# A macaron block on one Trainium2 core: other orders in the first and last feed-forward steps

## The chip, the cores and the metric

The kernel runs on one core of a Trainium2 chip, as one program. The time of a run is the device time in microseconds; a version's time is the median of its runs. The five engines of a core are called here as in the profile: PE (TensorE: matmuls), ACT (ScalarE: functions and copies), DVE (VectorE: elementwise work and reductions), POOL (GpSimd: elementwise work beside DVE) and SP (SyncE: it issues the transfers). Each engine works through its own list of instructions in order, and semaphores say when one may start.

## What is computed

For 8 sequences of 512 tokens with 128 features, three residual stages follow each other:

```python
x = x + 0.5 * ffn(layernorm(x))        # FFN1
x = x + mamba(layernorm(x))
x = x + 0.5 * ffn(layernorm(x))        # FFN2, with the same weights

def ffn(x):                            # x: tokens x 128
    logits = x @ router_w + router_b   # 8 experts
    gates = softmax over the two largest logits, 0 for the others
    routed = sum over e of gates[:, e] * (silu(x @ w1[e]) * (x @ w3[e])) @ w2[e]
    shared = sum of two more experts, without gates
    return routed + shared
```

The ten experts have 64 hidden features each. `mamba` is a state-space block: a projection, a short convolution, a chunked scan and an output projection.

## The kernel before, in words

A stage handles one sequence per *step*. The first and the last steps of a stage are written out by hand and the six between run in a loop (`run_middle`); what stands in each engine's list, and in which order, is set by hand in `scalar_program`, `vector_program` and `tensor_program`, and for the loop by the functions called `step`. The experts go in five *chunks* of two: chunk 0 is the two shared ones, chunks 1 to 4 are gated. Written as name(sequence, chunk), with `last` = 7, the parts of a feed-forward step are:

- `up_gate`, `up_value` on PE: x times w1 and times w3, three matmuls each of 128x512 (a product is split into high and low parts, lines L65, L66, L67), into two PSUM banks; `up` is both. Two pairs of banks alternate, so an up waits for the product of the chunk two before it.
- `silu` on ACT (L424): Silu of the first bank. `gated` on DVE (L473): the second bank times the chunk's gate lines; it has to wait for these to land. `product` on DVE (L482): the two results multiplied, the hidden h.
- `high_part` on ACT (L434) and `low_part` on POOL (L394): h split in two. For the very last chunk `last_low` on DVE (L505) makes the low part, after POOL's for chunk 3.
- `down` on PE: three matmuls with w2, summed over the five chunks in one bank; then `out_copy` on ACT (L439), `back` on PE (four transposes, L554) and `residual` on DVE (L499), which adds to X. For FFN2 SP then stores the sequence.
- The gates of the next sequence are made on the way: `scaled` (ACT, L144) applies the norm to a tile of 128 tokens, `x_turn` (PE, L272) turns the four tiles, `x_high` (ACT) and `x_low` (DVE, L283) split them, `router` (PE, L291 and L292) makes the logits, and class `Gates` works through 17 small operations on DVE: `largest`, `equal`, `order`, `first_of`, `mark`, `remove`, `largest` again, `distance` (L205), then from `equal` to `mark` (L196) for the second expert; `denominator` waits for one power on POOL (`softmax_power`, L302), which waits for `distance`. `join` (L227) writes the gates.
- `gates_turn` (PE, L554) turns the gates, `gates_out` (ACT, L417) copies them out, and SP issues four transfers that spread one gate line each over a chunk's rows (`ffn_gate<-ffn_gT`).

In the first step of each stage there is no earlier work to hide those transfers behind, so PE spreads the gate lines of chunks 1 to 3 with a matmul (`first_spread`, L568), DVE multiplies first without the gate (`first_product`, L488) and then with it (`first_gated`, L494).

In the last step of FFN1, mamba's weights are prepared between the parts (`weights.turn_x`, `scalar_dt`, `vector_dt`, ...), and mamba begins: `norm_m.scaled` makes mamba's four tiles of sequence 0 on ACT, and `m.x_turn` (PE, L1621) turns them into a bank that product(7,3) must have left, a wait that stands in the code as

```python
f1.bank_free(last, 3)
m.x_turn(0, 0, ffn1.PG[0])
f1.up(last, 1, 4)
```

Its own `x_high` and `x_low` follow, on ACT (L1207) and DVE (L1324). `m.x_turn` also waits for all four tiles.

Of the kernel before, what the change touches and what calls it, by code (L numbers as in the profile page):

```python
# [69 lines left out]
def run_middle(engine, step):  # L70

    with engine.Fori(0, B // 2 - 1) as k:
        step(k * 2 + 1, 1)
        step(k * 2 + 2, 0)
# [1873 lines left out]
def scalar_program(act, ffn1, mamba, ffn2, loading, weights, signals):  # L1948
    f1, m, f2 = ffn1.scalar(act), mamba.scalar(act), ffn2.scalar(act)
    norm1, norm_m, norm2 = ffn1.norm, mamba.norm, ffn2.norm  # L1950
    last = B - 1

    ffn1.begin_scalar(act)
    loading.scalar_loads(act)
    loading.scalar_table(act)
    signals.start(act, signals.scalar)
    loading.scalar_router(act)
    loading.scalar_gate(act)
    ffn1.routing.x_high(act, 0, 0, ffn1.PT)
    loading.scalar_value(act)  # L1960
    norm1.scaled(act, 1, 1)
    f1.silu(0, 0, 0)
    loading.scalar_half(act)
    loading.scalar_down(act)
    f1.first_silu(1)
    ffn1.routing.x_high(act, 1, 1, ffn1.PT)
    f1.first_silu(2)
    f1.gates_out(0, 0)
    f1.high_part(0, 0)
    f1.first_silu(3)  # L1970
    f1.high_part(0, 1)
    f1.high_part(0, 2)
    f1.silu(0, 0, 4)
    norm1.scaled(act, 2, 0, [0, 1])
    f1.high_part(0, 3)
    norm1.scaled(act, 2, 0, [2, 3])
    weights.scalar_taps(act)
    run_middle(act, f1.step)


    f1.silu(last, 1, 0)
    f1.gates_out(last, 1)
    f1.high_part(last - 1, 4)
    weights.scalar_bc(act)
    f1.silu(last, 1, 1)
    f1.high_part(last, 0)
    weights.scalar_x(act)
    f1.silu(last, 1, 2)
    f1.out_copy(last - 1)
    norm_m.scaled(act, 0, 0)  # L1990
    f1.high_part(last, 1)
    weights.scalar_dt(act)
    f1.silu(last, 1, 3)
    f1.high_part(last, 2)
    m.x_high(0, 0, ffn1.PG[0])
    f1.silu(last, 1, 4)
    norm_m.scaled(act, 1, 1, [0, 1])
    f1.high_part(last, 3)
    norm_m.scaled(act, 1, 1, [2, 3])
    f1.high_part(last, 4)  # L2000

    m.dt_exp(0)
    weights.scalar_rate(act)
    m.taps_copy(0, ffn1.PG[0])
    m.x_out(0, ffn1.PU[0])
    f1.out_copy(last)
    act.wait_ge(weights.own_skip, 2)
    m.x_skip(0)
    m.x_high(1, 1)
    m.bc_out(0)  # L2010
    weights.scalar_z(act)
    m.dt_exp(1)
    m.decays(0, 0)
    m.carries(0)
    m.cleared()
    m.spread_x(0, [0, 1])
    norm_m.scaled(act, 2, 0, [0, 1])
    m.exps(0)
    m.spread_x(0, [2, 3])
    norm_m.scaled(act, 2, 0, [2, 3])  # L2020
    m.taps_copy(1)
    m.states(0)
    ffn2.begin_scalar(act)
    run_middle(act, m.step)


    m.decays(last, 1)
    m.carries(last)
    m.states_copy(last - 1)
    m.exps(last)  # L2030
    norm2.scaled(act, 0, 0)
    m.x_out(last)
    m.y_copy(last - 1)
    ffn2.routing.x_high(act, 0, 0, mamba.decay_bank)
    m.bc_out(last)
    m.x_skip(last)
    m.spread_x(last)
    norm2.scaled(act, 1, 1)
    m.states_copy(last)

    f2.silu(0, 0, 0)
    m.y_copy(last)
    f2.first_silu(1)
    ffn2.routing.x_high(act, 1, 1, ffn2.PT)
    f2.gates_out(0, 0)
    f2.high_part(0, 0)
    f2.first_silu(2)
    f2.high_part(0, 1)
    f2.first_silu(3)
    f2.high_part(0, 2)  # L2050
    norm2.scaled(act, 2, 0, [0, 1])
    f2.silu(0, 0, 4)
    f2.high_part(0, 3)
    norm2.scaled(act, 2, 0, [2, 3])
    run_middle(act, f2.step)

    f2.silu(last, 1, 0)
    f2.gates_out(last, 1)
    f2.high_part(last - 1, 4)
    f2.silu(last, 1, 1)  # L2060
    f2.high_part(last, 0)
    f2.silu(last, 1, 2)
    f2.high_part(last, 1)
    f2.out_copy(last - 1)
    f2.silu(last, 1, 3)
    f2.high_part(last, 2)
    f2.silu(last, 1, 4)
    f2.high_part(last, 3)
    f2.high_part(last, 4)
    f2.out_copy(last)  # L2070


def vector_program(dve, ffn1, mamba, ffn2, loading, weights, signals, constant_columns):
    f1, m, f2 = ffn1.vector(dve), mamba.vector(dve), ffn2.vector(dve)
    norm1, norm_m, norm2 = ffn1.norm, mamba.norm, ffn2.norm
    last = B - 1
# [53 lines left out]
    f1.first_product(3)  # L2130
    g.order()
    g.first_of()
    f1.first_gated(3)
    g.mark(0)
    g.remove()
    g.largest(1)
    g.distance()
    g.equal(1)
    g.order()
    g.first_of()  # L2140
    g.mark(1)
    g.denominator()
    g.weights()
    g.place()
    g.join()
    weights.vector_skip(dve)
    run_middle(dve, f1.step)


# [12 lines left out]
    weights.vector_x(dve)  # L2162
    f1.gated(last, 1, 2)
    f1.product(last, 1, 2)
    weights.vector_dt(dve)
    weights.vector_raw(dve)
    f1.gated(last, 1, 3)
    f1.residual(last - 1)
    f1.product(last, 1, 3)
    m.x_low(0, 0, ffn1.PG[0])  # L2170
    f1.gated(last, 1, 4)
    f1.product(last, 1, 4)
# [95 lines left out]
    g.first_of()  # L2268
    g.mark(0)
    g.remove()  # L2270
    f2.first_gated(3)
    g.largest(1)
    g.distance()
    g.equal(1)
    g.order()
    g.first_of()
# [10 lines left out]
    for c in (1, 2):  # L2287
        f2.gated(last, 1, c)
        f2.product(last, 1, c)
    f2.gated(last, 1, 3)  # L2290
    f2.residual(last - 1)
    f2.product(last, 1, 3)
    f2.gated(last, 1, 4)
    f2.product(last, 1, 4)
    f2.last_low(last)
    f2.residual(last)

# [1 line left out]
def tensor_program(pe, ffn1, mamba, ffn2, loading, weights, signals):  # L2299
    f1, m, f2 = ffn1.tensor(pe), mamba.tensor(pe), ffn2.tensor(pe)  # L2300
    r1, r2 = ffn1.routing, ffn2.routing
    last = B - 1
# [134 lines left out]
    f2.down(0, 1)  # L2437
    run_middle(pe, f2.step)

    f2.up(last, 1, 0)  # L2440
    f2.gates_turn(last, 1)
    f2.down(last - 1, 2)
    f2.up(last, 1, 1)
    f2.down(last - 1, 3)
# [1 line left out]
    f2.up_value(last, 1, 2)  # L2446
    f2.down(last - 1, 4)
    f2.up(last, 1, 3)
    f2.back(last - 1)
    f2.down(last, 0)  # L2450
    f2.up(last, 1, 4)
    f2.down(last, 1)
    for c in (2, 3, 4):
        f2.down(last, c)
# [3 lines left out]
def program(nc, ins, out):  # L2458
    with ExitStack() as ctx:
# [11 lines left out]
        with nc.Block() as block:  # L2471
# [19 lines left out]
            @block.scalar  # L2491
            def _(act):
                scalar_program(act, ffn1, mamba, ffn2, loading, weights, signals)

            @block.vector
            def _(dve):
                vector_program(dve, ffn1, mamba, ffn2, loading, weights, signals, norms + routings)

            @block.tensor
            def _(pe):  # L2500
                tensor_program(pe, ffn1, mamba, ffn2, loading, weights, signals)
# [15 lines left out]
```

## Time and profile before

| | |
|---|---|
| median of 3 runs | 395.38 us |
| lowest and highest run | 395.15 and 396.52 us |
| the profiled execution | 393.94 us |
| its span, first to last instruction | 392.1 us |
| PE busy | 373.4 us (95%), 2517 matmuls |
| DVE, ACT, POOL busy | 317.6 us (81%), 279.3 us (71%), 228.7 us (58%) |
| chain that ended last | PE 21%, DVE 2%, issue 1%, POOL 1% |

The profile shows one execution. Busy time is the time in which an engine had an instruction at work; matmuls overlap each other, so PE's busy time is not its peak. In a timeline row the first number is the start in microseconds from the beginning of the span, the second the duration, and a bracket at the end says how long the engine stood idle just before and what ended that. The loop of FFN1 lies at about 26 to 109 us, mamba's steps at about 118 to 280, FFN2's loop from about 291 to 371.

### The profile page before, as it was taken

What the parts mean: (1) busy time and instruction counts of PE and PEld (TensorE: products, weight loads), DVE (VectorE), ACT (ScalarE), POOL (GpSimd) and SP (SyncE); (2) the same over time, 40 slices, a digit from 0 to 9 for tenths busy, and PEclk for the clock granted to TensorE, in tenths of its full rate; (3) what the DMA queues carried; (4) which work ended last, traced back from release to release, by engine and by line L of the source; (5) the groups of instructions that cost most, each with busy time, mean ns of one, the idle gap of its engine ahead of it and who ended that gap; (6) DMA issues with size and microseconds to landing.
All of it is one profiled execution on the core that took longest, in us unless ns stands there. A gap on an engine that the chain in (4) does not pass through costs nothing. (4 is left out here: it accounts for less than half of the span.)

```text
span 392.1 us, 9029 instructions
## 1 busy us (share of the span) xinstructions
PE 373.4 (95%) x2517; PEld 296.0 (75%) x2517; DVE 317.6 (81%) x1151; ACT 279.3 (71%) x584; POOL 228.7 (58%) x268
## 2 busy tenths in 40 slices
PE   7898999999997999999999999999999999999994
PEld 2566877787776776888888888888767877787872
DVE  6688898889887877787879687878698898889862
ACT  3766775677577797978788797989464676667652
POOL 5365667665755447636455656554265657665751
PEclk9999999999999999999999999999999999999999
DMA  9714224422440101100001010100004324532451
GB/s 206 200 28 109 42 66 107 109 47 60 107 109 0 29 5 24 28 9 23 20 7 27 0 27 0 27 0 2 9 20 107 86 79 107 134 88 72 111 129 54
DMA packets 24521, 23.67 MB, mean 60 GB/s; under 512 B 6440, under 2 KB 16688, under 8 KB 24496
## 3 DMA queue, kind: packets, MB, share of 16 engines
q1 hardware_dynamic: 24064, 23.30, 25.4%
q8 instruction: 10, 0.16, 0.2%
q10 hardware_dynamic: 432, 0.09, 0.1%
q14 instruction: 15, 0.12, 0.1%
HBM read 3.98 MB, written 2.10 MB: 16 GB/s over the span
## 5 line engine op out<-in xcount | busy, mean ns | idle before, releaser
L394 POOL TENSOR_TENSOR ffn_hl<-ffn_h,ffn_hh 128x512 fp32r<-128x512 f32 x78 | 100.7, 1290 | 57.1 <-ACT ffn_hh L434 56.5
L424 ACT ACTIVATE bank<-bank 128x512 f32<-128x512 f32 x58 | 33.7, 582 | 55.4 <-PE bank L67 55.3
L434 ACT ACTIVATE ffn_hh<-ffn_h 128x512 fp32r<-128x512 f32 x80 | 50.0, 625 | 3.3 <-DVE ffn_h L494 2.0
L473 DVE TENSOR_TENSOR ffn_pr<-ffn_gate,bank 128x512 f32<-128x512 f32 x58 | 39.8, 686 | 5.9 <-DMA ffn_gate<-ffn_gT 3.4
L1286 ACT ACTIVATE m_XB<-m_xdt 32x128 f32<-32x128 f32 x128 | 39.4, 307 | 3.1 <-DVE m_xdt L1486 1.7
L482 DVE TENSOR_TENSOR ffn_h<-ffn_pr,bank 128x512 f32<-128x512 f32 x58 | 39.8, 686 | 1.3
L65 PE MATMUL bank<-ffn_hh,wd_hi 128*128 128x512 f32 x80 | 35.6, 445 | 1.2 <-POOL ffn_hl L394 1.2
L65 PE MATMUL bank<-ffn_xh,wg_hi 128*128 128x512 f32 x80 | 35.3, 441 | 1.1 <-DVE ffn_h L482 1.0
L65 PE MATMUL bank<-ffn_xh,wu_hi 128*128 128x512 f32 x80 | 32.3, 404 | 0.0
L66 PE MATMUL bank<-ffn_hl,wd_hi 128*128 128x512 f32 x80 | 31.6, 396 | 0.0
L67 PE MATMUL bank<-ffn_xh,wu_lo 128*128 128x512 f32 x80 | 31.6, 395 | 0.0
L66 PE MATMUL bank<-ffn_xl,wg_hi 128*128 128x512 f32 x80 | 31.6, 394 | 0.0
L67 PE MATMUL bank<-ffn_xh,wg_lo 128*128 128x512 f32 x80 | 31.5, 394 | 0.0
L67 PE MATMUL bank<-ffn_hh,wd_lo 128*128 128x512 f32 x80 | 31.5, 394 | 0.0
L66 PE MATMUL bank<-ffn_xl,wu_hi 128*128 128x512 f32 x80 | 31.3, 391 | 0.0
L144 ACT ACTIVATE ffn_xn<-X,ffn_shift,ffn_rstd 128x128 f32 (+1 forms) x68 | 29.3, 484 | 1.6 <-POOL ffn_shift L127 1.5
L302 POOL TENSOR_TENSOR ffn_ed<-const,ffn_dm 128x4 f32<-128x4 f32 x16 | 16.6, 1038 | 18.0 <-DVE ffn_dm L205 17.9
L65 PEld LDWEIGHTS bank<-ffn_xh,wg_hi 128*128 128x128 f32 x80 | 15.0, 188 | 11.6 <-DVE ffn_h L482 7.7
L124 POOL TENSOR_TENSOR ffn_rstd<-ffn_ve,const 128x4 f32<-128x4 f32 x18 | 18.2, 1014 | 6.1 <-DVE ffn_ve L119 6.1
L1144 POOL TENSOR_TENSOR m_rstd<-m_ve,const 128x4 f32<-128x4 f32 x8 | 8.3, 1032 | 22.4 <-DVE m_ve L1438 22.4
L124 POOL TENSOR_TENSOR mamba_rstd<-mamba_ve,const 128x4 f32<-128x4 f32 x9 | 9.2, 1019 | 17.3 <-DVE mamba_ve L119 17.2
L65 PEld LDWEIGHTS bank<-ffn_xh,wu_hi 128*128 128x128 f32 x80 | 15.0, 188 | 3.8 <-issue 0.2
(265 smaller groups left out, 1082.8 us busy)
## 6 DMA issues: line engine op xcount, KB each, us to landing
ffn_gate<-ffn_gT SPq DMA_DIRECT2D x58, 256.0 KB, 4.1
X<-L_attn_u SPq DMA_DIRECT2D x8, 256.0 KB, 4.7
out<-X SPq DMA_DIRECT2D x8, 256.0 KB, 2.3
m_moved<-m_taps SPq DMA_DIRECT2D x8, 64.0 KB, 2.0
m_moved<-m_taps SPq DMA_DIRECT2D x8, 63.9 KB, 2.0
m_moved<-m_taps SPq DMA_DIRECT2D x8, 63.8 KB, 2.0
m_moved<-m_taps SPq DMA_DIRECT2D x8, 63.6 KB, 2.0
const<-constants SPq DMA_DIRECT2D x1, 454.0 KB
```

The lines of the kernel that those rows point to most:

```text
L65: pe.matmul(out, w_hi, x_hi, start=start, stop=False)
L66: pe.matmul(out, w_hi, x_lo, start=False, stop=False)
L67: return pe.matmul(out, w_lo, x_hi, start=False, stop=stop)
L124: pool.tensor_tensor(self.rstd[p][:, :], self.ve[p][:, :], self.mhalf, ALU.pow).then_inc(self.rstd_ready, 1)
L144: i = act.activation(self.xn[p][:, t:t + 1, :], self.x(s, t), ACT.Identity, bias=self.shift[p][:, t:t + 1], scale=self.rstd[p][:, t:t + 1])
L302: pool.tensor_tensor(self.ed[:, :, 0], self.R["euler"], self.dm[:, :], ALU.pow).then_inc(self.ed_ready, 1)
L394: pool.tensor_tensor(hl[c][:, :], h[c][:, :], hh[c][:, :], ALU.subtract).then_inc(self.hl_ready, 1)
L424: act.activation(out[:, :], self.PG[b][:, :], ACT.Silu).then_inc(self.sil_ready, 1)
L434: act.activation(hh[c][:, :], h[c][:, :], ACT.Copy).then_inc(self.hh_ready, 1)
L473: dve.tensor_tensor(pr[b][:, :], gate[c][:, :], PU[b][:, :], ALU.mult).then_inc(self.gated_ready, 1)
L482: dve.tensor_tensor(h[c][:, :], a[:, :], other[:, :], ALU.mult).then_inc(self.prod_ready, 1)
L1286: i = act.activation(dst, src, ACT.Copy)
```

## The change

Only orders change; each engine keeps the same operations, and the four tiles of one `scaled` are issued in two pairs. The first hunk is ACT's last step of FFN1, the second its last step of FFN2, the third to the sixth are DVE's (first step of FFN1, its last, first step of FFN2, its last), the last two PE's last step of FFN2.

```diff
@@ -1987,10 +1987,11 @@
     weights.scalar_x(act)
     f1.silu(last, 1, 2)
     f1.out_copy(last - 1)
-    norm_m.scaled(act, 0, 0)
+    norm_m.scaled(act, 0, 0, [0, 1])
+    f1.silu(last, 1, 3)
     f1.high_part(last, 1)
+    norm_m.scaled(act, 0, 0, [2, 3])
     weights.scalar_dt(act)
-    f1.silu(last, 1, 3)
     f1.high_part(last, 2)
     m.x_high(0, 0, ffn1.PG[0])
     f1.silu(last, 1, 4)
@@ -2054,8 +2055,8 @@
     norm2.scaled(act, 2, 0, [2, 3])
     run_middle(act, f2.step)
 
+    f2.gates_out(last, 1)
     f2.silu(last, 1, 0)
-    f2.gates_out(last, 1)
     f2.high_part(last - 1, 4)
     f2.silu(last, 1, 1)
     f2.high_part(last, 0)
@@ -2130,20 +2131,20 @@
     f1.first_product(3)
     g.order()
     g.first_of()
-    f1.first_gated(3)
     g.mark(0)
     g.remove()
     g.largest(1)
     g.distance()
+    f1.first_gated(3)
     g.equal(1)
     g.order()
     g.first_of()
     g.mark(1)
+    weights.vector_skip(dve)
     g.denominator()
     g.weights()
     g.place()
     g.join()
-    weights.vector_skip(dve)
     run_middle(dve, f1.step)
 
 
@@ -2162,11 +2163,11 @@
     weights.vector_x(dve)
     f1.gated(last, 1, 2)
     f1.product(last, 1, 2)
+    f1.gated(last, 1, 3)
+    f1.product(last, 1, 3)
     weights.vector_dt(dve)
     weights.vector_raw(dve)
-    f1.gated(last, 1, 3)
     f1.residual(last - 1)
-    f1.product(last, 1, 3)
     m.x_low(0, 0, ffn1.PG[0])
     f1.gated(last, 1, 4)
     f1.product(last, 1, 4)
@@ -2268,9 +2269,9 @@
     g.first_of()
     g.mark(0)
     g.remove()
-    f2.first_gated(3)
     g.largest(1)
     g.distance()
+    f2.first_gated(3)
     g.equal(1)
     g.order()
     g.first_of()
@@ -2287,11 +2288,10 @@
     for c in (1, 2):
         f2.gated(last, 1, c)
         f2.product(last, 1, c)
-    f2.gated(last, 1, 3)
+    for c in (3, 4):
+        f2.gated(last, 1, c)
+        f2.product(last, 1, c)
     f2.residual(last - 1)
-    f2.product(last, 1, 3)
-    f2.gated(last, 1, 4)
-    f2.product(last, 1, 4)
     f2.last_low(last)
     f2.residual(last)
 
@@ -2437,8 +2437,9 @@
     f2.down(0, 1)
     run_middle(pe, f2.step)
 
-    f2.up(last, 1, 0)
+    f2.up_gate(last, 1, 0)
     f2.gates_turn(last, 1)
+    f2.up_value(last, 1, 0)
     f2.down(last - 1, 2)
     f2.up(last, 1, 1)
     f2.down(last - 1, 3)
@@ -2446,9 +2447,9 @@
     f2.up_value(last, 1, 2)
     f2.down(last - 1, 4)
     f2.up(last, 1, 3)
+    f2.up(last, 1, 4)
     f2.back(last - 1)
     f2.down(last, 0)
-    f2.up(last, 1, 4)
     f2.down(last, 1)
     for c in (2, 3, 4):
         f2.down(last, c)
```

On ACT, the last step of FFN1, from silu(7,2) and the out_copy of sequence 6 (L439) to mamba's first x_high (L1207); L424 is silu(7,3), the first L434 high_part(7,1), L920 wdt's copy:

```order
 L424 ACTIVATE bank<-bank 128x512
 L439 ACTIVATE ffn_oT<-bank 128x512
-L144 ACTIVATE mamba_xn<-X,mamba_shift,mamba_rstd 128x128 x4
-L434 ACTIVATE ffn_hh<-ffn_h 128x512
+L144 ACTIVATE mamba_xn<-X,mamba_shift,mamba_rstd 128x128 x2
+L424 ACTIVATE bank<-bank 128x512
+L434 ACTIVATE ffn_hh<-ffn_h 128x512
+L144 ACTIVATE mamba_xn<-X,mamba_shift,mamba_rstd 128x128 x2
 L920 ACTIVATE wdt_parts<-bank 128x8
-L424 ACTIVATE bank<-bank 128x512
 L434 ACTIVATE ffn_hh<-ffn_h 128x512
 L1207 ACTIVATE m_xh<-bank 128x512
```

silu(7,3) has moved up past wdt's copy, high_part(7,1) and two of mamba's tiles.

On PE, the last step of FFN2, from up_value(7,3), which writes bank 3; `ffn_oT` is back(6), `ffn_hh0` down(7,0), banks 1 and 4 belong to up(7,4). Before:

```order
L65 MATMUL bank3<-ffn2_xh1,wu_hi 128x512
L66 MATMUL bank3<-ffn2_xl1,wu_hi 128x512
L67 MATMUL bank3<-ffn2_xh1,wu_lo 128x512
L554 MATMUL bank5<-const,ffn_oT 128x128 x4
L65 MATMUL bank2<-ffn_hh0,wd_hi 128x512
L66 MATMUL bank2<-ffn_hl0,wd_hi 128x512
L67 MATMUL bank2<-ffn_hh0,wd_lo 128x512
L65 MATMUL bank1<-ffn2_xh1,wg_hi 128x512
L66 MATMUL bank1<-ffn2_xl1,wg_hi 128x512
L67 MATMUL bank1<-ffn2_xh1,wg_lo 128x512
```

Now:

```order
L65 MATMUL bank3<-ffn2_xh1,wu_hi 128x512
L66 MATMUL bank3<-ffn2_xl1,wu_hi 128x512
L67 MATMUL bank3<-ffn2_xh1,wu_lo 128x512
L65 MATMUL bank1<-ffn2_xh1,wg_hi 128x512
L66 MATMUL bank1<-ffn2_xl1,wg_hi 128x512
L67 MATMUL bank1<-ffn2_xh1,wg_lo 128x512
L65 MATMUL bank4<-ffn2_xh1,wu_hi 128x512
L66 MATMUL bank4<-ffn2_xl1,wu_hi 128x512
L67 MATMUL bank4<-ffn2_xh1,wu_lo 128x512
L554 MATMUL bank5<-const,ffn_oT 128x128 x4
```

up(7,4), six matmuls, stands directly behind up(7,3); the transposes of back(6) and down(7,0) come after it.

On DVE, the first step of FFN2, in the gates of sequence 1; L494 is first_gated(3), L184 the second `largest`, L205 the `distance`:

```order
 L196 TENSOR_TENSOR ffn_one<-ffn_key,ffn_km 128x4x8
 L199 SCALAR_TENSOR_TENSOR ffn_lg<-ffn_one,ffn_lg 128x32
-L494 TENSOR_TENSOR ffn_h<-ffn_pr,bank 128x512
 L184 TENSOR_REDUCE ffn_top<-ffn_lg 128x4
 L205 TENSOR_TENSOR ffn_dm<-ffn_top 128x4
+L494 TENSOR_TENSOR ffn_h<-ffn_pr,bank 128x512
 L187 TENSOR_TENSOR ffn_eq<-ffn_lg,ffn_top 128x32
 L190 TENSOR_TENSOR ffn_key<-ffn_eq,const 128x32
```

first_gated(3) has moved behind two operations of the gates; in FFN1's first step it moves behind four.

## Rows read from the trace of the kernel before

**Rows 1.** Page, part 1: busy us (share of the span) and instructions of each engine.

```profile
PE 373.4 (95%) x2517; PEld 296.0 (75%) x2517; DVE 317.6 (81%) x1151; ACT 279.3 (71%) x584; POOL 228.7 (58%) x268
```

**Rows 2.** Timeline, PE, last step of FFN1: start us, us, instruction, [idle before <-releaser].

```profile
116.04 0.40 PE L67 MATMUL bank<-ffn_xh,wu_lo 128*128 128x512 f32 x1
...
120.16 0.66 PE L1621 MATMUL bank<-const,mamba_xn 128*128 128x128 f32 x4 [2.06 <-DVE ffn_h L482]
```

**Rows 3.** Timeline, ACT, last step of FFN1.

```profile
115.55 1.65 ACT L144 ACTIVATE mamba_xn<-X,mamba_shift,mamba_rstd 128x128 f32<-128x128 f32 x4 [0.18 <-POOL mamba_shift L127]
117.11 0.61 ACT L434 ACTIVATE ffn_hh<-ffn_h 128x512 fp32r<-128x512 f32 x1
117.63 0.15 ACT L920 ACTIVATE wdt_parts<-bank 128x8 fp32r<-128x8 f32 x1
117.69 0.58 ACT L424 ACTIVATE bank<-bank 128x512 f32<-128x512 f32 x1
...
120.86 0.60 ACT L1207 ACTIVATE m_xh<-bank 128x512 fp32r<-128x512 f32 x1 [2.04 <-PE bank L1621]
```

**Rows 4.** Timeline, DVE, last step of FFN1.

```profile
119.43 0.68 DVE L482 TENSOR_TENSOR ffn_h<-ffn_pr,bank 128x512 f32<-128x512 f32 x1
```

**Rows 5.** Timeline, PE, last step of FFN2.

```profile
372.79 0.60 PE L554 MATMUL bank<-const,gates 128*128 128x128 f32 x4
...
378.83 0.50 PE L65 MATMUL bank<-ffn_xh,wg_hi 128*128 128x512 f32 x1 [0.55 <-DVE ffn_h L482]
```

**Rows 6.** Timeline, ACT, last step of FFN2.

```profile
371.91 0.87 ACT L144 ACTIVATE ffn_xn<-X,ffn_shift,ffn_rstd 128x128 f32 x2
...
373.49 0.59 ACT L417 ACTIVATE ffn_gT<-bank 128x512 f32<-128x512 f32 x1
...
380.53 0.58 ACT L424 ACTIVATE bank<-bank 128x512 f32<-128x512 f32 x1 [0.61 <-PE bank L67]
...
383.06 0.58 ACT L424 ACTIVATE bank<-bank 128x512 f32<-128x512 f32 x1 [1.42 <-PE bank L67]
```

**Rows 7.** Timeline, DVE, last step of FFN2.

```profile
371.58 0.43 DVE L227 TENSOR_TENSOR gates<-ffn_placed 128x256 f32<-128x256 f32 x1
...
377.27 0.69 DVE L473 TENSOR_TENSOR ffn_pr<-ffn_gate,bank 128x512 f32<-128x512 f32 x1 [2.95 <-DMA ffn_gate<-ffn_gT]
...
385.63 0.69 DVE L505 TENSOR_TENSOR ffn_hl<-ffn_h,ffn_hh 128x512 fp32r<-128x512 f32 x1 [1.05 <-POOL ffn_hl L394]
```

**Rows 8.** Timeline, POOL, last step of FFN2.

```profile
384.26 1.26 POOL L394 TENSOR_TENSOR ffn_hl<-ffn_h,ffn_hh 128x512 fp32r<-128x512 f32 x1 [1.24 <-ACT ffn_hh L434]
```

**Rows 9.** Timeline, ACT, first step of FFN1.

```profile
26.53 0.63 ACT L434 ACTIVATE ffn_hh<-ffn_h 128x512 fp32r<-128x512 f32 x1 [0.42 <-DVE ffn_h L494]
...
31.10 0.58 ACT L424 ACTIVATE ffn_sil<-bank 128x512 f32<-128x512 f32 x1
```

**Rows 10.** Timeline, DVE, first step of FFN1.

```profile
25.81 0.69 DVE L494 TENSOR_TENSOR ffn_h<-ffn_pr,bank 128x512 f32<-128x512 f32 x1 [0.48 <-PE bank L568]
...
27.08 0.16 DVE L205 TENSOR_TENSOR ffn_dm<-bank,ffn_top 128x4 f32<-128x4 f32 x1
...
31.70 0.69 DVE L482 TENSOR_TENSOR ffn_h<-ffn_sil,bank 128x512 f32<-128x512 f32 x1
```

**Rows 11.** Timeline, PE, first step of FFN1.

```profile
33.82 0.28 PE L291 MATMUL bank<-rw_parts,ffn_xh 128*128 128x16 f32 x1 [0.39 <-DVE ffn_xl L283]
```

**Rows 12.** Timeline, DVE, first step of FFN2.

```profile
290.05 0.69 DVE L494 TENSOR_TENSOR ffn_h<-ffn_pr,bank 128x512 f32<-128x512 f32 x1
...
291.89 0.19 DVE L196 TENSOR_TENSOR ffn_one<-ffn_key,ffn_km 128x32 f32<-128x32 f32 x1
```

**Rows 13.** Line L205: form and count, duration ns min/median/max, first and last start.

```profile
L205 DVE TENSOR_TENSOR ffn_dm<-ffn_top x2: 138/293/448, 273.3 to 290.9; 128x4 f32<-128x4 f32 x2
```

**Rows 14.** Timeline, POOL, first step of FFN2.

```profile
289.96 1.32 POOL L394 TENSOR_TENSOR ffn_hl<-ffn_h,ffn_hh 128x512 fp32r<-128x512 f32 x1
291.39 1.04 POOL L302 TENSOR_TENSOR ffn_ed<-const,ffn_dm 128x4 f32<-128x4 f32 x1
```

## The prediction

> **What bounds the kernel now.** The page comes first: TensorE (PE) works 373.4 us, 95% of the span [rows 1]. The change adds and removes no arithmetic, so it can gain only where PE stands still, and lose only where it makes PE stand longer. So the timeline was read next, at the four places the change touches, and in each the bracket behind an instruction: who ended the idle time before it. The reader should see the following. In the last step of FFN1, PE stands 2.06 us before it turns mamba's first tiles, until product(7,3) is out [rows 2, 4]; that product needs a Silu which ScalarE (ACT) runs at 117.69, behind all four of mamba's tiles [rows 3]. In the last step of FFN2, PE stands 0.55 us before up(7,3) [rows 5], because VectorE (DVE) stood 2.95 us for the first gate line [rows 7]; after that the chain ends in Silu, high part, low part, and the last low part [rows 6 to 8]. In the two first steps PE waits for DVE's chain into the next sequence's low part [rows 9 to 11], and for the gates.
>
> **Part 1, last step of FFN1: Silu between mamba's tiles.** Before, ACT runs four tiles (115.55, 1.65 us), high_part(7,1), wdt's copy, and only then silu(7,3) [rows 3]. The last matmul that this Silu needs starts at 116.04 and takes 0.40 [rows 2], so its input is there at 116.44. New: two tiles until 116.42 (a pair takes 0.87 [rows 6]), silu(7,3) at 116.48 until 117.06, high_part(7,1) from about 116.97, tiles 2 and 3 from about 117.49 (it was 0.52 from one to the next [rows 3]) until 118.36. On DVE gated(7,3) no longer stands behind vector_dt, which waits for ACT's copy; it follows product(7,2), at about 116.73, and product(7,3) runs from about 117.54 to 118.23. PE's turn of mamba's first tiles waits for two things: that product (118.23; it was 120.12 [rows 4]) and all four tiles (118.36; it was 117.20). The tiles now come last, so the turn starts at 118.41 where it was 120.16 [rows 2]: **minus 1.75**.
>
> What is late next: wdt's copy on ACT moves from 117.63 to about 118.25, and DVE's vector_dt, vector_raw and residual(6) queue behind it and end at about 119.5, before mamba's x_low, which needs ACT's x_high (120.86 and 0.60 before [rows 3], ending at about 119.7 now). This cover is 0.2 us; were it gone, each 0.1 would cost 0.1. POOL's low_part(7,2) hardly moves, since POOL's three norm operations stand before it, but its user, down(7,2), comes behind several other products. No DMA is tied to this place. Everything in mamba starts from that turn, so I take the whole 1.75 as kept to the end. Bounds: PE cannot gain more than its 2.06 of idle; and one ACT instruction (about 0.5) could still come in between, so minus 1.3 at least.
>
> **Part 2, last step of FFN2.** (a) The gates are done on DVE at 371.58 + 0.43 = 372.01 [rows 7], and PE turns them at 372.79, after the whole up(7,0) [rows 5]. Between up_gate and up_value the turn comes 0.70 sooner, at 372.09 (three matmuls of 0.23 each). It has its gates 0.08 before; a miss there costs no more than that. ACT copies the turned gates at 373.49, after silu(7,0); in the other order it is free at 372.78 and starts at about 372.80 [rows 6], and SyncE's four gate DMAs, issued after it, come 0.69 sooner. silu(7,0) is then 0.44 later, and product(7,0), still before up(7,2) needs it. So gated(7,1) moves from 377.27 [rows 7] to about 376.58, product(7,1) ends at 378.09, and PE's idle 0.55 goes: up(7,3) starts at about 378.14 instead of 378.83 [rows 5]. The later lines move with the first, as they are issued behind it.
>
> (b) up(7,4) stands directly behind up(7,3), ahead of back(6) and down(7,0), four transposes and three matmuls, about 1.14. It waits for product(7,2): gated at 378.10, the product 0.82 behind and 0.69 long, so 379.61, which is where up(7,3) ends; it starts at about 379.70. Its Silu comes 1.70 after the start of the up, as silu(7,3) did (380.53 against 378.83 [rows 5, 6]): at 381.40, where it was 383.06 [rows 6], 1.66 sooner. From there the chain is as before: high_part(7,3), POOL's 1.26 for its low part (384.26 before [rows 8]; about 382.6 now), DVE's last_low (385.63 before [rows 7]; about 383.98), down(7,4), back, residual, store. **Minus 1.65.** Residual(6) stands behind product(7,4) now and ends at about 383.5, in time before last_low; the store of sequence 6 is later by some 1.7 us, still ahead of the last one. Bounds: without (a), (b) alone moves the Silu by 1.0; with both and no new wait, 1.75.
>
> **Part 3, first step of FFN1: the gate chain ahead of first_gated(3).** first_gated(3) ran at 25.81, held until then by its gate line [rows 10]. Now mark, remove, largest and distance come first. They stand 0.22 apart (the distance, their fourth, at 27.08 [rows 10]), now from 25.36, and first_gated(3) starts at about 26.12: 0.31 later. ACT's high_part(0,3) waited for it (26.53 [rows 9]), and ACT is the tight engine here: behind it stand two tiles, nine copies for mamba's weights, and then silu(1,0) at 31.10 [rows 9], whose product starts on DVE the moment it is out (31.70 [rows 10]); behind that come the statistics and the x_low for which PE waits at 33.82 [rows 11]. So the gates are sooner, by up to 0.6, but nothing can use it, since the chain to 33.82 runs through ACT, and that is 0.31 later: **plus 0.3**. vector_skip, some 0.5 us of DVE, moves ahead of the denominator, into time that ACT's chain covers. Bounds: nothing, to 0.45 if its copies wait for POOL.
>
> **Part 4, first step of FFN2: the same move.** Here first_gated(3) waited for nothing (290.05 [rows 12]). The distance, L205, took 448 ns in this step and 138 in the other one of its form [rows 13]; it began at 290.9 and ended at 291.3, and POOL's low part ran from 289.96 to 291.28 [rows 14]. So this DVE operation, with both inputs in SBUF, stood until POOL's low part was through. Moved up, it is issued at about 290.37 and still ends at 291.3, so POOL's softmax power starts when it did, at 291.39, and gains nothing; but first_gated(3) is now stuck behind it and runs from 291.23 to 291.92. equal to mark follow until about 292.68, past the 292.43 at which the power is ready [rows 14], so the denominator is 0.26 later than before, and with it the gates, DVE's next products and PE's next two waits: **plus 0.26**. Without the hold it would be minus 0.07. A longer hold is a rival.
>
> The Trainium skill (SBUF — State Buffer, "Who interferes with whom") says that a VectorE operation with two SBUF inputs and a GpSimd one that reads SBUF take an exclusive lock, for a whole instruction. L205's row agrees. The softmax power does not: L196, with two SBUF inputs, took its usual 0.19 at 291.89, inside the power's 291.39 to 292.43 [rows 12, 14].
>
> **Sum.** 0.3 - 1.75 + 0.26 - 1.65 = about -2.8 us. The profiled execution took 393.94 us (a span of 392.1 and 1.84 around it), so 391.1 there; the median of the runs is 395.38, 1.44 more, so **392.6** for the median. That is -0.7%; 0.5% (1.98 us) is about what a measurement of this kernel can tell from no change.
>
> **Rivals.**
> A. *The gate chains pay.* If neither ACT nor the hold binds, DVE's chain sets both first steps: minus 0.7 and minus 0.1 instead of plus 0.56, in all -4.2, 391.2. Against it: 31.10 + 0.58 is 31.68, and the product is at 31.70 [rows 9, 10].
>
> B. *The hold catches the mark too.* In FFN2's first step the mark starts at about 292.50, 0.16 before POOL's low part of chunk 3. If it falls behind, it stands until 293.93 and the gates are 0.87 later: in all -2.2, 393.2. For it: the margin is small. Against it: it starts first. By the skill's rule as written the power too would hold equal to mark, which leads to this case; L196's row speaks against that.
>
> C. *Slower.* The mamba loop falls into another rhythm. If in its seven steps a DVE operation on the chain met a POOL operation as L205 did, it could stand for up to a whole one, 1.3 us [rows 14]: seven times that is 9.1, in all +6.3, 401.7; from three steps on, the gain is gone. Against: nothing in the loop changes, and all of it starts from PE's turn.
>
> D. *A gain is absorbed.* Only one of parts 1 and 2 reaches the end, the other meets a wait I did not see: about -1.1, 394.3.
>
> **How the numbers follow.** Forecast 0.62, A 0.12, B 0.12, C 0.05, D 0.09. The forecast's own bounds (parts 1 and 2 at 1.3 to 2.06 and 1.0 to 1.75, parts 3 and 4 at 0 to 0.45 and -0.07 to 0.87, not all at one end) give 391.5 to 393.7; A reaches to 391.2, B lies inside, and half of D and the scatter of the medians (the three runs span 1.37) take the upper end to 394.2. Outside: C, half of D, tails. Faster by over 0.5% (below 393.4): 0.9 of the forecast, A, most of B: 0.74. Within 0.5%: 0.21. Slower by over 0.5%: 0.05.
>
> **What would show it.** Right: PE's turn of mamba's tiles starts some 0.4 us after down(7,0) instead of 2.06, released by ACT's tiles; in the tail gated(7,1) still waits for its DMA but PE's 0.55 is gone, and the last up's Silu comes about 1.6 us after the third's instead of 2.5. PE's wait for x_low in FFN1's first step grows from 0.39 to over 1.5, and L205 in FFN2's first step reads about 0.9 us. Wrong: L205 there at 0.14 to 0.2; the wait at 33.82 shorter or gone; a longer step of mamba's loop.

## The result, and the profile after

| | before | with the change |
|---|---|---|
| median of 22 runs each, compared with each other | 397.86 us | 394.09 us |
| lowest and highest | 393.83 and 401.11 us | 391.03 and 400.25 us |
| ratio, 95% interval | | 0.991, 0.9887 to 0.9932 |
| the profiled execution | 393.94 us | 394.13 us |
| its span and mean granted clock | 392.1 us, 0.999 | 392.3 us, 0.991 |
| PE busy in it | 373.4 us (95%) [rows 1] | 377.0 us (96%) |

The ratio leaves out runs more than 1.5% above the fastest run of the same kernel.

The change is faster, by 0.9%; -0.71% was forecast (392.6 against 395.38), just inside the interval. The absolute time, 394.09, lies 1.5 us above the forecast and just inside the range's upper end, because the base moved: before itself came to 397.86 in this comparison, not to the 395.38 of the three runs shown. Against that 395.38 the change is only 1.29 us lower, where 2.78 was forecast. Taken on 397.86, the ratio gives 394.3, a little past the range's end; taken on 395.38, it gives 391.8.

The two profiled executions have nearly the same span, though the change saved some 2.8 us in its own four places. To see this, each place is read against an instruction just ahead of it, since everything in the trace of after is displaced by what came before. First, rows of before that serve as such marks, from the timelines of PE: the second pair of spread matmuls in FFN1's first step, back(6) in FFN1's last one, and the routers of sequences 1 and 2 around FFN2's first step.

```profile
24.75 1.02 PE L568 MATMUL bank<-ffn_gT,spread_first 128*128 128x512 f32 x2
...
116.80 0.60 PE L554 MATMUL bank<-const,ffn_oT 128*128 128x128 f32 x4
...
284.44 0.17 PE L291 MATMUL bank<-rw_parts,ffn_xh 128*128 128x16 f32 x1
...
297.75 0.28 PE L291 MATMUL bank<-rw_parts,ffn_xh 128*128 128x16 f32 x1 [0.31 <-DVE ffn_xl L283]
```

**Last step of FFN1, after**, PE and DVE. The columns are as in [rows 2].

```profile
117.09 0.60 PE L554 MATMUL bank<-const,ffn_oT 128*128 128x128 f32 x4
118.79 0.63 PE L1621 MATMUL bank<-const,mamba_xn 128*128 128x128 f32 x4 [0.40 <-ACT mamba_xn L144]
...
117.83 0.69 DVE L482 TENSOR_TENSOR ffn_h<-ffn_pr,bank 128x512 f32<-128x512 f32 x1
...
120.09 0.69 DVE L1324 TENSOR_TENSOR m_xl<-bank,m_xh 128x512 fp32r<-128x512 f32 x1 [0.25 <-ACT m_xh L1207]
```

PE's 2.06 [rows 2] are 0.40, and ACT's tiles end them. From back(6) to the turn it is 1.70 us where it was 3.36: minus 1.66. x_low waits for ACT's x_high alone, so vector_dt, vector_raw and the residual are through in time.

**Last step of FFN2, after**: the gates' copy, the first gated product, up(7,4), silu(7,4) and the last low part, with DVE's gates as the mark.

```profile
373.50 0.42 DVE L227 TENSOR_TENSOR gates<-ffn_placed 128x256 f32<-128x256 f32 x1
374.67 0.60 ACT L417 ACTIVATE ffn_gT<-bank 128x512 f32<-128x512 f32 x1
378.46 0.69 DVE L473 TENSOR_TENSOR ffn_pr<-ffn_gate,bank 128x512 f32<-128x512 f32 x1 [1.76 <-DMA ffn_gate<-ffn_gT]
381.55 0.48 PE L65 MATMUL bank<-ffn_xh,wg_hi 128*128 128x512 f32 x1
383.23 0.58 ACT L424 ACTIVATE bank<-bank 128x512 f32<-128x512 f32 x1 [0.36 <-PE bank L67]
385.82 0.69 DVE L505 TENSOR_TENSOR ffn_hl<-ffn_h,ffn_hh 128x512 fp32r<-128x512 f32 x1 [0.49 <-POOL ffn_hl L394]
```

The gates are copied 1.17 us behind their start where it was 1.91 [rows 6, 7], the first gated product stands 4.96 behind them where it was 5.69, PE stands before neither of the two ups, and last_low comes 12.32 behind the gates where it was 14.05 [rows 7]: minus 1.73.

**First step of FFN1, after.**

```profile
24.66 1.02 PE L568 MATMUL bank<-ffn_gT,spread_first 128*128 128x512 f32 x2
30.27 0.66 PE L554 MATMUL bank<-const,gates 128*128 128x128 f32 x4 [1.36 <-DVE gates L227]
34.08 0.28 PE L291 MATMUL bank<-rw_parts,ffn_xh 128*128 128x16 f32 x1 [0.83 <-DVE ffn_xl L283]
...
26.07 0.69 DVE L494 TENSOR_TENSOR ffn_h<-ffn_pr,bank 128x512 f32<-128x512 f32 x1
27.53 1.41 DVE L901 COPY lnb_cols<-lnb 128x256 f32<-128x256 f32 x1
31.96 0.69 DVE L482 TENSOR_TENSOR ffn_h<-ffn_sil,bank 128x512 f32<-128x512 f32 x1 [0.43 <-ACT ffn_sil L424]
```

The router starts 9.42 behind the spread pair; it was 9.07 [rows 11]: plus 0.35. first_gated(3) is later by as much (1.41 behind the mark, 1.06 before [rows 10]). The product of silu(1,0) now shows its wait for ACT openly, 0.43. The gates are not sooner but later: PE turns them 5.61 behind the mark, 5.19 before (at 29.94), since the copy L901, part of vector_skip, took 1.41 ahead of them.

**First step of FFN2, after.**

```profile
286.05 0.17 PE L291 MATMUL bank<-rw_parts,ffn_xh 128*128 128x16 f32 x1
299.61 0.28 PE L291 MATMUL bank<-rw_parts,ffn_xh 128*128 128x16 f32 x1 [0.29 <-DVE ffn_xl L283]
...
291.98 0.92 DVE L205 TENSOR_TENSOR ffn_dm<-ffn_top 128x4 f32<-128x4 f32 x1
294.09 0.19 DVE L196 TENSOR_TENSOR ffn_one<-ffn_key,ffn_km 128x32 f32<-128x32 f32 x1
294.79 0.76 DVE L214 TENSOR_TENSOR ffn_gk<-ffn_ed,ffn_gk 128x4 f32<-128x4 f32 x1
...
291.56 1.32 POOL L394 TENSOR_TENSOR ffn_hl<-ffn_h,ffn_hh 128x512 fp32r<-128x512 f32 x1
294.24 1.29 POOL L394 TENSOR_TENSOR ffn_hl<-ffn_h,ffn_hh 128x512 fp32r<-128x512 f32 x1 [0.23 <-ACT ffn_hh L434]
```

L205 reads 0.92 us and ends with POOL's low part, as forecast. From router to router it is 13.56 where it was 13.31: plus 0.25. The mark (L196) is 0.15 ahead of POOL's next low part and not caught. L214 is: this operation, the last step of the gates' weights, also has both inputs in SBUF, and takes 0.76 us, until that low part, chunk 3's, is through at 295.53. It did so before too:

```profile
292.87 0.82 DVE L214 TENSOR_TENSOR ffn_gk<-ffn_ed,ffn_gk 128x4 f32<-128x4 f32 x1
...
292.40 1.27 POOL L394 TENSOR_TENSOR ffn_hl<-ffn_h,ffn_hh 128x512 fp32r<-128x512 f32 x1
```

Behind the router of sequence 1, L214 ends at 9.25 before and at 9.50 now, the same 0.25 as the next router.

The four places sum to -2.8 us. **Where this one execution lost them again** is seen in the table by stretches (busy us of PE, PEld, DVE, ACT and POOL with their instructions, then PEclk, the granted clock, the DMA share and GB/s). Before, then after:

```profile
150.00:155.00 5.00, 5.00 (x30) 4.23 (x30) 4.26 (x23) 2.83 (x8) 3.74 (x5) 1.00 0.01 2
```

```profile
150.00:155.00 5.00, 5.00 (x18) 4.01 (x18) 4.44 (x22) 2.98 (x8) 3.07 (x5) 0.66 0.00 0
195.00:200.00 5.00, 5.00 (x33) 4.31 (x33) 3.89 (x13) 4.64 (x15) 4.43 (x6) 0.80 0.17 39
200.00:205.00 5.00, 5.00 (x91) 4.48 (x92) 2.37 (x6) 3.64 (x8) 2.25 (x3) 0.86 0.00 0
```

PE's clock was granted at less than full speed at two places inside mamba, where in the profiled execution of before it was 1.00 throughout. Of mamba's seven steps (from one turn of m_xc to the next) five are as long as before within 0.05 (17.1 to 18.5 us); the two with these stretches take 23.40 and 19.79 where they were 22.00 and 18.27. That is 1.4 and 1.5 us, as much as the four places had saved.

### The profile page after: what moved, and what is told of

Its sections match the earlier page's. It is cut to its first block and busy times, and to the rows that moved or that the text cites. A ratio compares the mean times of both kernels' runs of the same rounds, so it can differ in the third digit from the quotient of the medians.

```text
span 392.3 us, 9029 instructions
## 1 busy us (share of the span) xinstructions
PE 377.0 (96%) x2517; PEld 298.4 (76%) x2517; DVE 319.0 (81%) x1151; ACT 279.5 (71%) x584; POOL 228.7 (58%) x268
## 5 line engine op out<-in xcount | busy, mean ns | idle before, releaser
L424 ACT ACTIVATE bank<-bank 128x512 f32<-128x512 f32 x58 | 33.8, 582 | 54.5 <-PE bank L67 54.4
L434 ACT ACTIVATE ffn_hh<-ffn_h 128x512 fp32r<-128x512 f32 x80 | 50.1, 626 | 3.5 <-DVE ffn_h L494 2.9
L302 POOL TENSOR_TENSOR ffn_ed<-const,ffn_dm 128x4 f32<-128x4 f32 x16 | 16.6, 1037 | 17.2 <-DVE ffn_dm L205 17.1
```

The lines of the kernel that those rows point to most:

```text
L302: pool.tensor_tensor(self.ed[:, :, 0], self.R["euler"], self.dm[:, :], ALU.pow).then_inc(self.ed_ready, 1)
L424: act.activation(out[:, :], self.PG[b][:, :], ACT.Silu).then_inc(self.sil_ready, 1)
L434: act.activation(hh[c][:, :], h[c][:, :], ACT.Copy).then_inc(self.hh_ready, 1)
```

## Experiments

The spans of all runs, each with its granted clock (the mean over the execution, 1.00 being full speed), let kernels be compared at the same clock. They stand in steps of 1.4 to 1.5 us: those of before at 392.1 to 392.2 (clock 1.00), 393.5 to 393.7 (mostly 0.993 to 0.996), 394.9 to 395.3 (0.989 to 0.991), and so on to 401.3 (0.972). A straight line with one common slope through the spans at 0.985 and above gives 3.2 us for each 0.01 of clock, and each kernel's span at full clock:

| kernel | runs on the line | span at full clock, us | against before |
|---|---|---|---|
| before | 44 | 391.85 | |
| the change | 18 | 389.0 | -2.85 |
| the change, run once more | 10 | 389.0 | -2.85 |
| part 1 alone | 10 | 390.05 | -1.8 |
| part 2 alone | 12 | 390.05 | -1.8 |
| parts 3 and 4 alone | 8 | 392.6 | +0.75 |
| parts 1 and 2 | 9 | 388.5 | -3.35 |
| parts 1 and 2, one tap copy | 12 | 388.45 | -3.4 |
| the change with three more edits (the last experiment) | 6 | 387.75 | -4.1 |

Each is good to about 0.2 (standard error of the fit, 0.11 to 0.20). The executions at 0.997 and above say the same without a line: 392.1 to 392.2 us before, 389.2 to 389.7 with the change, 392.7 to 392.9 with parts 3 and 4 alone, 388.7 with parts 1 and 2, 388.0 and 388.1 with the three more edits. The span is 1.84 us less than the time.

### The parts alone

Edits: of the diff above, only its first and fourth hunks (part 1); only its second, sixth, seventh and eighth (part 2); only its third and fifth (parts 3 and 4); and all but these two (parts 1 and 2).

> The kernel before with part 1 alone (last step of FFN1: silu(7,3) between mamba's tiles, product(7,3) ahead of vector_dt). My theory: PE's turn of mamba's first tiles starts 1.6 to 1.8 us sooner after its neighbours, its idle time falls from 2.06 to about 0.4, all of it reaches the end: about -1.7 us, -0.4%. Rival (the gain meets a later wait, such as x_low or the router of mamba's weights): the turn is sooner, but mamba's first conv or its second step starts where it did, and the time is within 0.3 us of before at equal clock.

Measured: 395.23 us (before 396.92; ratio 0.9981, 0.9952 to 1.001, which alone says little); at equal clock -1.8, so the rival falls. PE's turn stands 1.70 behind back(6), its wait is 0.41:

```profile
116.90 0.60 PE L554 MATMUL bank<-const,ffn_oT 128*128 128x128 f32 x4
118.60 0.63 PE L1621 MATMUL bank<-const,mamba_xn 128*128 128x128 f32 x4 [0.41 <-ACT mamba_xn L144]
```

> The kernel before with part 2 alone (last step of FFN2: gates turned within up(7,0), gates copied out ahead of silu(7,0), up(7,4) directly behind up(7,3)). My theory: PE's 0.55 before up(7,3) gone, last_low about 1.7 us sooner against up(7,0), the end -1.65 us, -0.4%. Rival (only the order of the last two ups counts, the gate line is not what up(7,3) waited for): -1.0 us, and PE still stands before up(7,3).

Measured: 395.01 us, ratio 0.9964 (0.9939 to 0.999); at equal clock -1.8. last_low is 12.34 behind the gates, as with the whole change, and PE's 0.55 is gone. The rival falls.

> The kernel before with parts 3 and 4 alone (both first steps: the gate chain ahead of first_gated(3), vector_skip ahead of the denominator). My theory: a loss of about 0.25 us in each, +0.5 us in all (+0.13%): the router of FFN1's second sequence at 34.08 where it was 33.82, L205 in FFN2's first step about 0.9 us long where it was 0.45. Rival (the gates set both first steps, rival A of the prediction): the routers 0.7 and 0.1 sooner, in all -0.8 us.

Measured: 396.07 us, ratio 1.0006 (0.9967 to 1.0046); at equal clock +0.75. The rival falls. The rows here, of this kernel's PE:

```profile
24.82 1.02 PE L568 MATMUL bank<-ffn_gT,spread_first 128*128 128x512 f32 x2
34.23 0.28 PE L291 MATMUL bank<-rw_parts,ffn_xh 128*128 128x16 f32 x1 [0.84 <-DVE ffn_xl L283]
...
284.86 0.17 PE L291 MATMUL bank<-rw_parts,ffn_xh 128*128 128x16 f32 x1
298.44 0.28 PE L291 MATMUL bank<-rw_parts,ffn_xh 128*128 128x16 f32 x1 [0.31 <-DVE ffn_xl L283]
```

The routers stand 9.41 and 13.58 behind their marks: plus 0.34 and plus 0.27, 0.6 together. Two of the change's four moves cost time.

> The change without its two first steps (parts 1 and 2 only). My theory: -3.4 us against before (-0.86%), 0.5 us faster than the whole change at equal clock. Rival (the first steps' new order pays, or the parts do not add): no faster than the whole change, -2.9 us or less.

Measured: 393.53 us, ratio 0.9911 (0.9879 to 0.9943); at equal clock -3.35, 0.5 below the whole change. The parts add within the 0.2 of the fit, and the first steps' new order takes 0.5 back.

### Which half of part 2 brings what

The edit leaves PE and ACT as they were around the gates, and moves only the ups and DVE's residual. PE's half of it:

```diff
     f2.up(last, 1, 3)
+    f2.up(last, 1, 4)
     f2.back(last - 1)
     f2.down(last, 0)
-    f2.up(last, 1, 4)
```

> The kernel before with part 2(b) alone: up(7,4) directly behind up(7,3); the gates are still turned after up(7,0) and copied out after silu(7,0). My theory: -1.0 us of the tail; PE still stands about 0.5 us before up(7,3), since the first gate line is as late as before; last_low starts about 14.05 - 1.0 = 13.05 us behind the gates on VectorE (before: 385.63 - 371.58). Rival (the gate line costs nothing once the ups stand together): the whole 1.7 of part 2 comes from (b), last_low 12.35 behind the gates as with both.

Measured (one run, 396.35 us beside 396.9): PE still stands 0.56 before up(7,3), and last_low is 13.08 behind the gates: minus 0.97. The rival falls. So the gates turned within the up bring the other 0.74.

```profile
374.96 0.43 DVE L227 TENSOR_TENSOR gates<-ffn_placed 128x256 f32<-128x256 f32 x1
...
388.04 0.69 DVE L505 TENSOR_TENSOR ffn_hl<-ffn_h,ffn_hh 128x512 fp32r<-128x512 f32 x1 [0.49 <-POOL ffn_hl L394]
```

### What sets FFN1's first step

The prediction said ACT's chain, not the gates. Two edits take time from one of them each. In the first, vector_skip goes back behind the join:

```diff
-    weights.vector_skip(dve)
     g.denominator()
     g.weights()
     g.place()
     g.join()
+    weights.vector_skip(dve)
```

> The whole change with vector_skip put back behind the join in FFN1's first step. My theory (ACT's chain of tiles, nine weight copies and silu(1,0) sets the router there): the copy of the norm's bias, 1.41 us long while POOL's low part ran, leaves the gate chain, the gates come about 1.3 us sooner and PE's wait before the gate turn shrinks from 1.36 to near nothing, but the router starts where it did, about 9.4 us behind PE's second spread pair (9.07 before, 9.42 with the change): its wait grows by as much. Rival A (the gate chain sets it): the router about 1 us sooner, near 8.4.

Measured (one run, 395.54 us beside 396.9). PE, first step of FFN1:

```profile
24.69 1.02 PE L568 MATMUL bank<-ffn_gT,spread_first 128*128 128x512 f32 x2
...
29.16 0.66 PE L554 MATMUL bank<-const,gates 128*128 128x128 f32 x4 [0.23 <-DVE gates L227]
...
34.11 0.28 PE L291 MATMUL bank<-rw_parts,ffn_xh 128*128 128x16 f32 x1 [1.47 <-DVE ffn_xl L283]
```

The gate turn is 1.14 sooner (4.47 behind the mark; 5.61 with the change), and the router stands at 9.42 all the same: PE waits 1.47 there in place of 0.83. Gates that come sooner bring nothing here: rival A falls for this kernel.

The second edit takes 1.2 us from ACT: one copy of 128 rows where four of 32 rows stood, each 0.40 long.

```diff
+        act.activation(self.tbc[:, :], self.rbc[:, :], ACT.Identity, scale=self.cw_bc[:, 0:1])
         for t in range(TAPS):
-            rows = slice(t * 2 * STATE, (t + 1) * 2 * STATE)
-            act.activation(self.tbc[rows, :], self.rbc[rows, :], ACT.Identity, scale=self.cw_bc[rows, t:t + 1])
             i = act.activation(self.tx[:, t, :], self.rx[:, :], ACT.Identity, scale=self.cw_x[:, t:t + 1])
```

(The loads bring each block's own tap into column 0.)

> The whole change, with the four 32-row copies of mamba's tap weights on ACT in FFN1's first step done as one copy of 128 rows (the same numbers, from a column that the loads lay out). It takes some 1.2 us out of ACT's chain ahead of silu(1,0). My theory: silu(1,0) and its product about 1.2 us sooner, x_low with them, PE's wait of 0.83 before the router gone, the router about 0.8 us sooner (8.6 us behind PE's second spread pair instead of 9.42); then the gates set PE. Rival A (the gate chain on VectorE sets the step): silu sooner, but product(1,0) and the router stay where they are, within 0.2.

Measured (one run, 392.01 us beside 396.9). ACT, DVE and PE:

```profile
29.73 0.58 ACT L424 ACTIVATE ffn_sil<-bank 128x512 f32<-128x512 f32 x1
...
31.41 0.68 DVE L482 TENSOR_TENSOR ffn_h<-ffn_sil,bank 128x512 f32<-128x512 f32 x1
...
24.64 1.02 PE L568 MATMUL bank<-ffn_gT,spread_first 128*128 128x512 f32 x2
33.52 0.28 PE L291 MATMUL bank<-rw_parts,ffn_xh 128*128 128x16 f32 x1 [0.32 <-DVE ffn_xl L283]
```

silu(1,0) comes 1.6 sooner, not 1.2: while the two kinds of copies alternated, each started about 0.41 behind the last, and the four of 128 rows that follow the one now take 1.26 together. The router is 0.54 sooner (8.88 behind the mark). The cause stands, the size was put too high: with ACT out of the way the product runs at 31.41, directly behind DVE's own products, which stand behind the gates. So ACT led DVE's list by only 0.5 us here.

### What holds the distance in FFN2's first step

POOL's softmax power is issued ahead of low_part(0,2):

```diff
+    ffn2.routing.softmax_power(pool, 1)
     f2.low_part(0, 2)
-    ffn2.routing.softmax_power(pool, 1)
     f2.low_part(0, 3)
```

> The whole change, with POOL's softmax power of sequence 1 issued ahead of low_part(0,2) in FFN2's first step, so that no POOL low part runs when the distance (L205) is issued. My theory (L205 takes 0.92 us because it stands until POOL's low part is through): L205 takes 0.14 to 0.20, first_gated(3) starts some 0.75 us sooner. What then follows depends on the mark, which the later low part may hold: gates between 0.8 sooner and 0.3 later. Rival (L205 is long for a reason of its own, such as waiting for its own operands): it stays at 0.4 or more.

Measured (one run, 394.27 us beside 396.9). DVE and POOL:

```profile
291.87 0.16 DVE L205 TENSOR_TENSOR ffn_dm<-ffn_top 128x4 f32<-128x4 f32 x1
292.58 0.19 DVE L187 TENSOR_TENSOR ffn_eq<-ffn_lg,ffn_top 128x32 f32<-128x32 f32 x1
...
293.25 1.21 DVE L196 TENSOR_TENSOR ffn_one<-ffn_key,ffn_km 128x32 f32<-128x32 f32 x1
...
292.11 1.04 POOL L302 TENSOR_TENSOR ffn_ed<-const,ffn_dm 128x4 f32<-128x4 f32 x1 [0.61 <-DVE ffn_dm L205]
293.12 2.52 POOL L394 TENSOR_TENSOR ffn_hl<-ffn_h,ffn_hh 128x512 fp32r<-128x512 f32 x2
```

Without a low part beside it L205 takes 0.16. Now the mark falls behind one and takes 1.21 where it was 0.19: the mechanism of rival B, in another place. The router of sequence 2 comes 13.78 behind that of sequence 1 (13.56 with the change, 13.31 before), so this order is worse still. Here too L214 ends (at 295.66) just behind POOL's low parts, 9.72 behind the router of sequence 1, another 0.22 later than with the change. While POOL's power ran, L187, with two SBUF inputs, took its usual 0.19 again.

### Does the change pay once ACT is relieved?

The first kernel has parts 1 and 2 and the one tap copy, with the first steps as before. The second is the whole change with the one tap copy, vector_skip behind the join, and FFN2's first step as before. The change itself ran beside them once more.

> Parts 1 and 2, the first steps in the order of before, and one copy of mamba's tap weights instead of four. My theory (ACT set FFN1's first step, and with 1.2 us taken from it VectorE's gates do, which are still in the old order here): the router 8.6 us behind PE's second spread pair (9.07 before), span at full clock 388.1 against 388.6 for parts 1 and 2 alone and 391.8 before: -3.7 us. Rival (the freed 1.2 us all reach the end): router at 7.9, -4.5 us.

Measured: 393.41 us (before 398.1; ratio 0.9901, 0.9866 to 0.9936); at equal clock -3.4. The router is 8.99 behind the mark (PE's spread pair starts at 24.70 here), only 0.08 sooner than before:

```profile
31.58 0.68 DVE L482 TENSOR_TENSOR ffn_h<-ffn_sil,bank 128x512 f32<-128x512 f32 x1
...
33.69 0.28 PE L291 MATMUL bank<-rw_parts,ffn_xh 128*128 128x16 f32 x1 [0.31 <-DVE ffn_xl L283]
```

Both the forecast of 8.6 and the rival fail: in the old order DVE's own list is through only 0.1 us before ACT's, so next to nothing of the freed 1.2 us is to be had.

> The whole change with one copy of the tap weights, vector_skip back behind the join, and FFN2's first step in the order of before. My theory: part 3's move of the gate chain pays once ACT no longer sets the step, since the gates are 0.66 us sooner: router about 7.9 to 8.0 us behind PE's second spread pair (9.42 with the change), FFN2's first step 0.26 sooner than with the change, span at full clock 387.4: -4.4 us against before (-1.1%), -1.6 against the change. Rival (PE's wait before up(1,0) for first_gated(3), 0.43, eats the gain): no better than the kernel with the old order, 388.1.

Measured: 391.3 us (ratio 0.9871, 0.9812 to 0.9931); at equal clock -4.1 against before and 1.2 below the change: the fastest version. Its PE:

```profile
24.80 1.02 PE L568 MATMUL bank<-ffn_gT,spread_first 128*128 128x512 f32 x2
...
33.08 0.28 PE L291 MATMUL bank<-rw_parts,ffn_xh 128*128 128x16 f32 x1 [0.31 <-DVE ffn_xl L283]
```

The router is 8.28 behind the mark (9.07 before, 9.42 with the change). Part 3's move of the gate chain does pay once ACT's copies no longer set the step; the rival falls. Against the kernel just above, which has the old order, the gates are 0.65 sooner (they start 3.87 behind the mark, 4.52 there) and the router 0.71. 7.9 to 8.0 was expected because the forecast was counted from that kernel's forecast 8.6, which came to 8.99.

> The change unaltered, on this chip. My theory (the parts were sized right; what moved the absolute time is how often TensorE's clock dips inside mamba, about 1.5 us each time, whatever the kernel): at an equal granted clock 2.6 to 2.9 us below before; its median anywhere between 391 and 395.5, as before's median moves with it. Rival (the change itself brings the dips on): at equal numbers of rounds it has more of them than before, and its advantage over before shrinks below 2 us in the medians.

Measured: 394.15 us beside 398.1 (ratio 0.9904, 0.9863 to 0.9945); at equal clock -2.85. The advantage repeats; the rival falls. Its profiled execution (span 395.2) again had a lower clock at two places, both inside mamba, and others than those of the first: at 138 to 142 us and at 234 to 244.

## Why the prediction was right, and where it was wrong

| term | forecast | in the trace of the change |
|---|---|---|
| part 1, Silu between mamba's tiles | -1.75 | -1.66 |
| part 2, gates within the up, ups together | -1.65 | -1.73 |
| part 3, FFN1's first step | +0.3 | +0.35 |
| part 4, FFN2's first step | +0.26 | +0.25 |
| sum | -2.8 | -2.8; -2.85 at equal clock |

**Part 1** went as worked out, instruction for instruction: product at 117.83 and turn at 118.79 where 117.54 and 118.41 were forecast, in an execution that entered the step 0.29 later; the 0.09 that is left is the difference between 1.75 and 1.66. The cover before x_low, put at 0.2, held.

**Part 2**: both halves are shown apart. (b) brings 0.97, with 1.0 forecast; the rest, 0.74, is (a)'s, with 0.65 forecast.

**Part 3**: the claim that ACT sets the step is shown by the gates that came 1.14 sooner and moved nothing. That vector_skip costs nothing holds too, but not as described: its copy met POOL's low part and took 1.41, so the gates came 0.42 later than before, where up to 0.6 sooner was forecast, and ACT's chain covered that. For the same reason one of the prediction's signs missed: PE's wait for x_low grew from 0.39 to 0.83 and not to over 1.5; with vector_skip back behind the join it is 1.47. What the prediction didn't see is how narrow the lead is: relieving ACT alone gives 0.5 here, and in the old order 0.1.

**Part 4**: L205 stood until POOL's low part was through and held first_gated(3), as forecast; the run with the power first shows the cause. But the path from there to the gates was another, and that the size fits is, by these rows, luck. The prediction went through the mark and the denominator, past the power. The denominator was late, by 0.31 behind the router, yet L214 two operations on stood for POOL's low part of chunk 3 in both kernels, for 0.82 before, which would have covered that. What made the gates later is this low part: it started 0.23 later, because ACT's high_part(0,3) waited 0.53 for the late first_gated(3). In three orders of this step L214 ends at 9.25, 9.50 and 9.72 behind the router of sequence 1, and the router of sequence 2 comes at 13.31, 13.56 and 13.78. No run moves that low part alone. In FFN1's first step, where one of L214's inputs lies in PSUM, it took 0.17 beside a low part.

On the rule of the Trainium skill (SBUF — State Buffer, "Who interferes with whom"), by which a VectorE operation with two SBUF inputs and a GpSimd one that reads SBUF shut each other out, the runs agree for POOL's low part with L205, L196 and L214 (0.92, 1.21 and 0.76 us), and contradict it for POOL's softmax power, beside which L187 took 0.19.

**Rivals.** A is wrong for this change; in FFN1's first step it comes true only with ACT relieved, as the last version shows. B did not occur in the change: the mark was ahead by 0.15 us, as its margin of 0.16 said; the hold that it feared for the mark was already on L214, in both kernels. C is excluded: five of mamba's seven steps are as before, and the two others differ where the clock does. D is excluded by parts 1 and 2 alone and together.

**The step that failed** is the last one of the sum: "the median of the runs is 395.38, 1.44 more, so 392.6 for the median", and with it "the scatter of the medians (the three runs span 1.37) take the upper end to 394.2". It took 1.44, the distance of the three runs' median from one execution, for a constant that every execution of either kernel carries. Measured, that distance is 3.9 us for before (397.86 less 393.94) and 3.3 for the change (394.09 less 390.8, which is its 389.0 at full clock plus 1.84). It is no constant but a place on a ladder: the profiled execution of before ran at clock 0.999, two of the three runs beside it stood, by their times less 1.84, one step higher and one two steps, and most executions stand two or three steps up. Before's medians in the three comparisons were 397.86, 396.92 and 398.1. So the size of the change was right, and the base it was set on was 1.5 to 2.7 us too low; the allowance for the scatter was too small as well.

That the change gained 3.8 between the medians, and 2.85 at equal clock, is in part the same scatter: its 22 runs had a mean clock of 0.990, the 58 of before in the other two comparisons 0.988, which by the line is some 0.6 us. The clocks of before's 22 runs are not on record. Whether the order of work has any part in that difference is left open.

## What to carry to other kernels

Count idle time at the one engine that is full, ask at each gap which instruction ends it, and walk the list of the engine that issues that one: a Silu that four independent tiles can let pass was worth 1.7 us, and two ups issued together 1.0. An earlier operation is worth something only if its engine's list sets the next wait; here gates that came 1.1 us sooner moved nothing until another engine's copies were shortened. A delay has to be followed to its end in the same way: the late denominator cost nothing, since an operation behind it stood longer for another engine. And before a small gain is set on a median, find out what the executions differ in: three that agree within 1.4 us can all stand on the low steps.

## What the runs showed of the hardware that was not expected

The granted clock drops for stretches of 3 us and more, at places that differ from one execution to the next. Apart from the end of the run, the thirteen profiled executions show 17 of them: 15 inside mamba, some places recurring (from 138, 150 and 232 us on, in three executions or more), and two in FFN1 (from 31 us on with the ups alone, from 35 with vector_skip put back). The two in the execution of the change cost 1.4 and 1.5 us, and the times of one kernel stand on steps of that size. A longer one costs several steps: with parts 1 and 2 and one tap copy a single one from 177 to 187 us came with a span of 393.0, 4.5 above that kernel's 388.45 at full clock.

In the first such place of the profiled execution of the change, by stretches of 1 us, PE had been partly idle in the stretch at 147 us and full at 148 and 149; in those from 150 to 153 the clock fell to its lower level, 1.2 GHz (0.50), and it was back at 2.4 GHz at 154 with PE full throughout. At the second place, from 198 to 201, PE had been full in every stretch from 190 on. Two stretches of the first:

```profile
147.00:148.00 1.00, 0.72 (x3) 0.40 (x3) 0.85 (x3) 1.00 (x3) 1.00 (x2) 1.00 0.36 84
151.00:152.00 1.00, 1.00 (x4) 0.81 (x3) 0.85 (x2) 0.43 (x1) 0.98 (x2) 0.50 0.00 0
```

A DVE copy with a single input can also stand behind POOL: the copy of the norm's bias (L901, 128x256) took 1.41 us, from 27.53 on, beside POOL's low part, which ran from 27.50 to 28.80 in that execution, and 0.28 before, where no low part ran beside it.
